# Routing seams of a two-layer block: held products re-counted, drain transposes regrouped, router rows moved ahead of statistics

**Trace summary.** One profiled execution on the slowest core, in us unless ns is written; L12 is line 12 of the kernel. 1 busy time (PEld: TensorE's weight loads), 2 busy tenths in 40 slices (PEclk: granted clock), 3 DMA queues, 4 the chain that ended last, 5 costly groups with the idle time before them and its releaser, 6 DMA issues. The chain is left out here.

```text
span 521.1 us, 11603 instructions
## 1 busy us (share of the span) xinstructions
PE 438.5 (84%) x3048; PEld 383.8 (74%) x3048; DVE 380.0 (73%) x1501; ACT 337.9 (65%) x934; POOL 288.5 (55%) x329
## 2 busy tenths in 40 slices
PE   2689994879999996889988999998974598999991
PEld 1579883869999985666766777775763497999891
DVE  5799985737767631699999799999898564766661
ACT  1468872137767724998985999997783106777660
POOL 4764441067530024888886688886561017677762
PEclk9999996699999997999996999998897589999996
DMA  8942232133431110001110112111001203222210
GB/s 242 305 143 73 70 89 65 1 82 104 117 93 37 38 37 21 10 12 31 31 37 25 31 39 55 31 31 33 20 22 34 27 15 110 73 80 81 72 47 21
DMA packets 45070, 32.42 MB, mean 62 GB/s; under 512 B 13524, under 2 KB 39508, under 8 KB 45012
## 3 DMA queue, kind: packets, MB, share of 16 engines
q1 hardware_dynamic: 39892, 19.11, 13.1%
q0 software_dynamic: 5120, 12.62, 8.9%
HBM read 19.10 MB, written 12.62 MB: 61 GB/s over the span
## 5 line engine op out<-in xcount | busy, mean ns | idle before, releaser
L428 POOL DMA_INDIRECT big<-rows,gidx x64 | 61.2, 957 | 55.8 <-DVE gidx L1153 28.7
L633 PE MATMUL bank<-X,w 128*128 x624 | 83.1, 276 | 1.7 <-ACT X L837 1.5
L643 PE MATMUL bank<-WE,hT 128*128 x624 | 83.2, 276 | 1.6 <-ACT hT L850 0.5
L633 PEld LDWEIGHTS bank<-X,w 128*128 128x128 f32 x624 | 75.8, 192 | 3.2 <-issue 3.2
L643 PEld LDWEIGHTS bank<-WE,hT 128*128 128x128 f32 x624 | 75.9, 192 | 3.0 <-issue 3.0
L672 PE MATMUL bank<-xbT,WB 128*128 128x256 f32 x224 | 64.1, 423 | 7.0 <-ACT iq L891 6.5
L1182 DVE TENSOR_SCALAR hT<-bank,w 128x128 f32<-128x128 f32 x156 | 47.6, 347 | 25.0 <-PE bank L633 12.0
L842 ACT ACTIVATE w<-WE 128x644 f32 x78 | 57.2, 734 | 2.1 <-DVE big L1194 1.1
L672 PEld LDWEIGHTS bank<-xbT,WB 128*128 128x128 f32 x224 | 43.8, 210 | 18.5 <-ACT iq L891 11.7
L448 POOL DMA_INDIRECT X<-x,pidx x32 | 31.6, 988 | 44.9 <-DMA x<-big 37.4
L850 ACT ACTIVATE hT<-bank,w 128x128 f32<-128x128 f32 x156 | 48.4, 365 | 9.1 <-PE bank L633 9.1
(11 more groups left out here) (164 smaller groups left out, 1025.9 us busy)
## 6 DMA issues: line engine op xcount, KB each, us to landing
WE<-w_experts SPq DMA_DIRECT2D x2, 2048.0 KB, 11.4
rows<-xf SPq DMA_DIRECT2D x32, 128.0 KB, 2.1
rows<-X SPq DMA_DIRECT2D x32, 128.0 KB, 2.4
X<-x SPq DMA_DIRECT2D x4, 512.0 KB, 6.8
x<-big SPq DMA_DIRECT2D x32, 64.0 KB, 1.5
big<-rows,gidx POOLq DMA_INDIRECT x64, 2.8
WB<-w_idx SPq DMA_DIRECT2D x1, 640.0 KB, 5.3
WE<-b SPq DMA_DIRECT2D x1, 512.0 KB, 12.5
```

Of the source, the lines that this page charges most:

```text
L428: pool.indirect_dma_start(xg[:, j, :], None, rows_dram[n], bass.IndirectOffsetOnAxis(ap=gidx[:, j:j + 1], axis=0)).then_inc(f["g"][j % G_R ...
L633: mm = pe.matmul(bank[r + 2 * (k // 2)][:, k % 2 * P:(k % 2 + 1) * P], w1[st.slot(1, 4)][:, k * P:(k + 1) * P], moving, start=True, stop=True)
L643: mm = pe.matmul(bank[4 + r][:, 0:D], hT[r][:, k, :], WE[:, bass.ds(expert[(s - 2) % EXPERTS], 1), W2_AT + k * D:W2_AT + (k + 1) * D].rear ...
```

**Old kernel.**

| | us |
|---|---|
| median of 3 runs | 522.06 (520.95 to 523.09) |
| profiled execution, its own time | 522.93 |
| span of its trace | 521.1 |

**Task.**

```python
x = x + attn_a(layernorm(x))      # 4 heads of 32: k = softmax over tokens; out = q (k^T v) w_out + b + input
x = x + ffn(layernorm(x))
x = x + attn_b(layernorm(x))      # index scores from 4 relu heads, top 32 keys a query kept, softmax, V, w_o
x = x + ffn(layernorm(x))

def ffn(xt):                      # xt: 4096 tokens x 128
    logits = xt @ Wr + br                                  # 8 experts
    probs = softmax(logits); gate = max(probs); idx = argmax(probs)
    h1 = relu(einsum('th,ehf->etf', xt, W1) + b1)          # 128 -> 512
    ye = einsum('etf,efh->eth', h1, W2) + b2
    y = einsum('te,eth->th', one_hot(idx), ye) * gate
```

**Modification.**

- Stage a, VectorE: the normalisation that writes `xf` moves from behind the next batch's input normalisation to the front of the step, ahead of the batch statistics (`spread`) and of `Gs`.
- End of stage a, TensorE and ScalarE: in the last steps the transposes of `xf` and the router use banks 6 and 2 in turn (`late`), with waits one batch looser (`spare`), the transpose ahead of the router; 3 held products stand before each.
- The first 24 tiles' routing differences and exponentials are placed inside the last steps of both stages, and so are some choices and gates.
- Held products: 16 new ones ahead of the rank products; 32 become 22 ahead of the slot products, 28 behind them. Ahead of stage b 60 become 44, then a wait for the first gathered batch and 14 more.
- `shifts` of batch 0 comes before the statistics of batch 1.
- End of stage b: 26 and 5 held products in step B + 1, 16 in B + 2, 3 in B + 3.
- GpSimd's rotation in stage b gets one more wait, for `xf` of three batches before.

```diff
 ROW = 2 * D + 1
 NEG = -3.0e38
-KEEP_ROUTE, KEEP_GATHER = 32, 60
+KEEP_SLOTS, KEEP_ROUTE, KEEP_RANK, KEEP_GATHER, KEEP_STATS = 22, 28, 16, 44, 14
 AHEAD = 8
...
             return bass.ds(b * C, C)
+        def late(b):
+
+            return bank[2] if isinstance(b, int) and b >= B - 3 and b % 2 else bank[6]
+
         def loaded(engine, table, at, count, top):
...
                 b, r = s, s % 2
                 if b < B:
+                    after(pool, tails[1]["xf"], b - 2)
                     pool.wait_ge(b_["pje"], 8 * b + 7)
...
         @block.tensor
         def _(pe):
-            def router(n, b, r, where):
+            def router(n, b, r, where, spare=0):
                 t = tails[n]
                 pe.wait_ge(t["xfT"], b + 1)
-                after(pe, t["lg"], b)
+                after(pe, t["lg"], b - spare)
                 for c in range(C):
...
                     pe.transpose(where, ident, ident)
-            def turn_xf(n, b, r, where):
+            def turn_xf(n, b, r, where, spare=0):
                 t = tails[n]
                 pe.wait_ge(t["xf"], b + 1)
-                after(pe, t["xfT"], b)
-                after(pe, t["lg"], b)
+                after(pe, t["xfT"], b - spare)
+                after(pe, t["lg"], b - spare)
                 for c in range(C):
...
                 if st.base == 6:
                     pe.wait_ge(ld_w, 80)
+                if st.base >= B + 2:
+                    if st.on(5, B):
+                        keep_clock(3, bank[1][:, 0:P])
+                        turn_xf(0, st.item(5), st.slot(5, 2), late(st.item(5)), 1)
                 if st.on(6, B):
-                    router(0, st.item(6), st.slot(6, 2), bank[6][:, S:S + C * E])
+                    router(0, st.item(6), st.slot(6, 2), late(st.item(6))[:, S:S + C * E],
+                           int(st.base >= B + 4))
                 if st.on(0, B):
...
                     after(pe, a_Hs, p)
                     pe.matmul(bank[7][:, 0:D], WA[:, 0:D], Gs[q][:, :], start=True, stop=True).then_inc(a_H, 1)
-                if st.on(5, B):
+                if st.on(5, B) and st.base < B + 2:
                     turn_xf(0, st.item(5), st.slot(5, 2), bank[6])
...
             def route_tensor(n):
+                keep_clock(KEEP_RANK, bank[1][:, 0:P])
                 pe.wait_ge(rt["rank"], n + 1)
...
                     pe.matmul(bank[3][:, 0:D], bv_rep[:, :], WB[:, 7 * D:8 * D], start=True, stop=True)
                     pe.matmul(bank[4][:, 0:D], WB[:, 8 * D:9 * D], WB[:, 7 * D:8 * D], start=True, stop=True).then_inc(b_["wvo"], 1)
-                keep_clock(KEEP_ROUTE, bank[2][:, 0:P])
+                keep_clock(KEEP_SLOTS, bank[2][:, 0:P])
                 pe.wait_ge(rt["part"], n + 1)
...
             pe.wait_ge(b_["vo"], 2)
             keep_clock(KEEP_GATHER, bank[4][:, 0:P])
+            pe.wait_ge(b_["x"][0], 16 * C)
+            keep_clock(KEEP_STATS, bank[4][:, 0:P])
             def turn_rows(b, r):
...
                             mm.then_inc(b_["idx"], 1)
+                if st.base == B + 3:
+                    keep_clock(3, bank[2][:, 0:P])
                 if st.on(4, B):
...
                     project(1)
                     project(2)
+                if st.base == B + 1:
+                    keep_clock(26, bank[2][:, 0:P])
                 if st.on(2, B):
...
                     mm.then_inc(b_["pj"], 1)
                     index_scores(0)
+                if st.base == B + 1:
+                    keep_clock(5, bank[2][:, 0:P])
                 if st.on(2, B):
...
                 if st.on(-1, B):
                     turn_rows(st.item(-1), st.slot(-1, 2))
+                if st.base == B + 2:
+                    keep_clock(16, bank[2][:, 0:P])
                 if st.on(3, B):
...
                 act.wait_ge(t["R"], b + 1)
                 act.activation(logits[:, tiles(b), :], where.rearrange("p (c e) -> p c e", c=C), ACT.Copy).then_inc(t["lg"], 1)
+
+            def route_exp(n, k):
+                lo, hi = ((0, EARLY), (EARLY, T))[k]
+                act.wait_ge(rt["sub"], 2 * n + k + 1)
+                act.activation(r_b[:, lo:hi, :], r_a[:, lo:hi, :], ACT.Exp).then_inc(rt["exp"], 1)
...
                     after(act, a_ctx, p - 1)
                     act.activation(ek[q][:, :, :], bank[5][:, 0:S].rearrange("p (c d) -> p c d", c=C), ACT.Copy).then_inc(a_ek, 1)
+                if st.on(5, B) and st.base >= B + 2:
+                    xf_out(0, st.item(5), st.slot(5, 2), late(st.item(5))[:, 0:S])
                 if st.on(6, B):
-                    logits_out(0, st.item(6), bank[6][:, S:S + C * E])
+                    logits_out(0, st.item(6), late(st.item(6))[:, S:S + C * E])
+                if st.base == B + 2:
+                    route_exp(0, 0)
                 if st.on(1, B):
...
                     act.activation(va[r][:, :, :], bank[1][:, 0:S].rearrange("p (c d) -> p c d", c=C),
                                    ACT.Copy).then_inc(a_va, 1)
-                if st.on(5, B):
+                if st.on(5, B) and st.base < B + 2:
                     xf_out(0, st.item(5), st.slot(5, 2), bank[6][:, 0:S])
             act.activation(bv_rep[:, :], ones, ACT.Copy, scale=COL[:, 9:10]).then_inc(b_["row"], 1)
-
-            def route_exp(n, k):
-                lo, hi = ((0, EARLY), (EARLY, T))[k]
-                act.wait_ge(rt["sub"], 2 * n + k + 1)
-                act.activation(r_b[:, lo:hi, :], r_a[:, lo:hi, :], ACT.Exp).then_inc(rt["exp"], 1)
...
                                            bias=w1[st.slot(1, 4)][:, B1_AT + k:B1_AT + k + 1]).then_inc(f["hA"], 1)
-            route_exp(0, 0)
             route_exp(0, 1)
...
                     after(act, b_["PV"], C * (p - 1))
                     act.activation(prT[q][:, :, :], bank[4][:, :].rearrange("p (c k) -> p c k", c=C), ACT.Copy).then_inc(b_["prT"], 1)
+                if st.base == B + 1:
+                    route_exp(1, 0)
                 if st.on(0, B):
...
                         act.activation(pen[:, c, :], wk[m][:, c, :], ACT.Identity, scale=-1.0,
                                        bias=far[:, :]).then_inc(b_["pen"], 1)
-                if st.base == B + 1:
-                    route_exp(1, 0)
             route_exp(1, 1)
...
                     after(dve, a_Gs, p - 1)
                     dve.reciprocal(einv[q][:, :], esum[st.slot(2, 4)][:, :]).then_inc(a_einv, 1)
+                if st.on(4, B):
+                    n, m = st.item(4), st.slot(4, 2)
+                    after(dve, tails[0]["store"][m], 32 * st.lap(4, 2))
+                    after(dve, tails[0]["T"], n - 1)
+                    normalise(tails[0], "xf", lambda c: one_tile(n, c), xf[m], mv3, rs3, n, m)
                 if st.on(3, B):
...
                 if st.on(-1, B):
                     twice_normal(st.item(-1), st.slot(-1, 2))
-                if st.on(4, B):
-                    n, m = st.item(4), st.slot(4, 2)
-                    after(dve, tails[0]["store"][m], 32 * st.lap(4, 2))
-                    after(dve, tails[0]["T"], n - 1)
-                    normalise(tails[0], "xf", lambda c: one_tile(n, c), xf[m], mv3, rs3, n, m)
                 if st.on(1, B):
...
                     after(dve, a_G, p - 1)
                     dve.tensor_tensor(cm[q][:, :], bank[3][:, 0:D], const("blocks"), ALU.mult).then_inc(a_cm, 1)
+                if st.base == B + 1:
+                    dve.wait_ge(ld_wb, 48)
+                    dve.wait_ge(rt["exp0"], 1)
+                    route_differences(0, 0)
                 if st.on(2, B):
...
                         dve.scalar_tensor_tensor(acc, yb[r][:, :], gm[r][:, :], acc, ALU.mult, ALU.add).then_inc(f["y"], 1)
-            dve.wait_ge(ld_wb, 48)
-            dve.wait_ge(rt["exp0"], 1)
-            route_differences(0, 0)
             route_choices(0, 0)
...
                 spread_x2(Step(u))
                 aggregate_both(Step(u))
-            shifts(Step(0), 0)
+                if u == -2:
+                    shifts(Step(0), 0)
             for st in (Step(s) for s in range(B + 3)):
...
                     if i == 0 and st.on(3, B):
                         xf_b(st)
+                    if i == 0 and st.base == B + 1:
+                        route_differences(1, 0)
                     if i == 0 and st.on(-1, B):
...
                             dve.match_replace(wk[r][:, c, :], m8[:, c, :], wk[r][:, c, :], NEG).then_inc(b_["v"], 1)
                     beside(i)
-                if st.base == B:
-                    route_differences(1, 0)
                 if st.base == B + 1:
                     route_choices(1, 0)
+                if st.base == B + 2:
                     route_gates(1, 0)
```

**Effect.** New time over old: 0.9667, so faster.

The changed kernel takes 504.98 us (median of 10 runs, 501.62 to 505.62) against 520.93 us for the kernel before in the same comparison (10 runs, 519.05 to 525.73). The ratio is 0.9667, with a 95% interval of 0.9636 to 0.9698: 3.3% faster, 16.0 us. The profiled executions took 522.93 us before and 503.15 us after (spans 521.1 and 501.2 us), so the two traces lie 19.9 us apart, some more than the medians.

A forecast was written before the change was run, and what follows sets the result against it. At three seams nothing is saturated: short VectorE, ScalarE and TensorE operations run in sequence while TensorE mostly waits at a low clock. Gains of 6 + 3 + 4 less 1.5 make 11.5 us, so 510.5 us; range 505.5 to 517.

The forecast's parts named there:

- the one on stage b: Stage b's steady steps: should stay as they were, since GpSimd's new wait is met about 1 us early; no gain counted.
- the early xf in stage a: Stage a: xf ahead of the statistics lies between X and Gs; costs 0.1 us a step, 1.5 us in all.
- the first seam: End of stage a and routing: two-bank drain gains 4.7 us, fewer held products before the slot table 1.4; together 6 us.
- the second seam: Start of stage b: held products near the gather keep the clock up, 2 us; earlier shift 1 us; together 3 us.
- the third seam: End of stage b: faster probability products, differences and gates moved forward, earlier transposes and router, less delayed slot product; 4 us.
- The way to a slower kernel: Stage a grows 0.6 us in 16 steps, held products overrun at low clock, seams give only 6 us: 526 us; slower: 0.03.

**Why the prediction fell short.**

The forecast was 510.5 us with a range down to 505.5; the kernel takes 504.98. The direction was right, the time 5.5 us too high. The step that failed is the one on stage b: the forecast counted nothing for the new wait of GpSimd on VectorE's xf, and that wait is the largest single cause of the gain. Put alone into the old kernel it gave 9.3 us; taken alone out of the new one it cost 7.3 us.

**Missed: one wait on GpSimd is the largest single gain.** The prediction said that stage b's steps should stay, and called the new wait harmless because it is met about 1 us early. For most steps that is so: in eight of the thirteen that have both, xf ended 1.1 us ahead of GpSimd's first multiply. In fourteen of the sixteen steps the pair of operations that writes xf took 0.6 us at most. But in two steps the multiply came right behind a gather, and the second xf operation was caught behind GpSimd's two multiplies: it took 3.17 us instead of 0.33 and ended 0.1 us after the second multiply. TensorE idled for 2.26 us in the first of them, and in the steps behind the two its granted clock was 0.71 and 0.74 instead of 1.00. Together the steps from the first to the 15th attention result took 166.66 us, and 154.80 with the change: 11.9 us of the 19.9 between the two traces. That this is the wait, and no held product, is shown from both sides. With the wait alone the old kernel went from 521.91 to 512.60 us (ratio 0.9821, 0.9731 to 0.9911), and the new kernel without it took 512.28 us (ratio to the old kernel 0.9813, 0.9742 to 0.9884) against 504.98 (0.9667, 0.9636 to 0.9698). With a wait for an xf long done, the old kernel kept both stalls and took 521.60 us in its one run.

The Trainium skill, page "SBUF — State Buffer", section "SBUF: two separate sides", states that VectorE and GpSimd share one pair of SBUF ports as an exclusive lock, held for a whole instruction, against VectorE instructions in a two-port mode or, where the GpSimd instruction reads SBUF, with two SBUF inputs, and that the loser blocks fully. The trace agrees in kind: a full stop that ends with a GpSimd multiply, here the second of two in a row. The same section of the Trainium skill states that whichever starts first gets the pair; if the recorded starts gave that order, xf would have passed first. By the records the caught xf started at 272.7 us and GpSimd's multiply at 273.30, and xf should have ended at about 273.05, so here the order of the recorded starts doesn't tell who gets through. GpSimd's gather was under way from 272.32 us, before xf; but it lay the same way beside xf in the kernels with the wait, where xf took its 0.33 us, so the gather alone doesn't hold xf up. What the runs show is that a semaphore which lets GpSimd's multiply go only once xf is done prevents the stall, although by the records the multiply starts no later behind the gather's start (0.98 us without the wait, 0.96 with it). That the shared ports are what xf is caught on, and at what moment GpSimd takes them, was not measured apart and stays open.

**Mis-sized: the early xf in stage a.** It was taken as 0.1 us a step, 1.5 us in all; the last X came 4.2 us later, and with xf put back it came 4.1 us earlier again, the kernel then taking 500.08 us. In the middle of the stage the estimate was right: four steps took 15.27 us instead of 14.74, 0.13 us each. The term left out the last three steps, where VectorE has little else to do and the path from one result X over the statistics, `Gs` and the two products behind it (`H`, `Hs`) to the next X is the whole step. There nothing hides the xf: 4.00, 3.33 and 3.40 us instead of 3.32, 2.89 and 2.85, 1.7 us. In the first of them xf also waited 0.59 us for GpSimd's reciprocal deviation. Another 1.5 us arose in the second and third step; two runs of the old stage a, which differed from the old kernel only in stage b's wait, were 1.1 and 1.3 us longer in these two steps as well, so it isn't settled that the order did it.

**Right in size: the first seam.** Forecast 6 us for the end of stage a and the routing behind it, 4.7 from the drain with two banks and 1.4 from fewer held products. (The times that the forecast gives for the two, 90.01 to 85 and 100.44 to 98.7, would make 5.0 and 1.7.) Measured from the last result X to the scan of the ranks 4.2 with the early xf and 4.9 with xf in its old place (11.84 to 7.64 and 6.91 us), and from the scan to the gather indices 1.2 and 1.8 (12.54 to 11.36 and 10.73 us). Batches no longer wait for one another's logits, and the first 24 tiles' chain runs while the last xf is transposed.

**Right in size: the second seam.** Forecast 3 us for the start of stage b, 2 from a clock kept up by held products and 1 from the earlier shift; measured 3.2 us from the first gather to the first score sum: the 14 projections took 3.62 instead of 5.50 us, and the way from the first batch's statistics to its normalised rows took 2.23 us (194.34 to 196.57) instead of 3.20 (195.17 to 198.37), as the shift now stands ahead of the second batch's statistics. The 44 and 14 held products left TensorE idle for 1.39 us twice instead of 3.90 us at once, and its granted clock stayed 1.00.

**Right in size: the third seam.** Forecast 4 us for the end of stage b, measured 3.9: 2.1 up to the last attention result and 1.8 from there to the indices. The probability products took 1.16 us where 1.15 was said. No run took the several edits of a seam apart, so what each of them gave is read from the traces and not shown.

**Feared, and hardly seen.** The way to a slower kernel was that steps of stage a grow by 0.6 us and held products run past what they wait for. The held products do so in one place, the 16 ahead of the ranks, 0.63 us at the low clock. Growth of that size came in the last three steps alone, with 0.4 to 0.7 us, apart from the unsettled second and third.

In sum, by the two traces: 12.5 us at the seams against a forecast of 13, 4.2 lost in stage a against 1.5, and 11.9 from a stall that the old trace held and the forecast overlooked (the other stretches, -0.5 and 0.2). That the time lies only 0.5 us outside the range is partly luck: without the wait the change gave 9.6 us (521.91 to 512.28), less than the 11.5 forecast, and the wait more than made up for it. The medians give 16.0 us, 3.9 less than the two traces: the profiled run of the kernel before was slower than its median (522.93 against 520.93), that after faster (503.15 against 504.98).

**What to carry to other kernels.**

Before pricing a new wait between two engines, list the duration and the interval of the same instruction over all steps, not over one: a steady loop that has two steps of 14.8 us among steps of 11 holds something that a wait can remove, even one that seems always met. Where VectorE and GpSimd both work from SBUF, a semaphore that orders a short VectorE operation ahead of a long GpSimd one can be worth far more than it costs: here 7 to 9 us. In this kernel a piece of work that was moved forward to be ready early cost more than it gave, because it then lay between the end of one step and the start of the next, most of all in the drain, where nothing hides it.

**What the runs showed of the hardware.**

- A VectorE `tensor_scalar` of 128x128 f32 between SBUF tiles took 3.17 us instead of 0.33 when GpSimd's f32 multiplies of 128x512 followed a gather in its queue, though its record starts 0.6 us before theirs. With the same alignment and a GpSimd wait for it, 0.33 us. A `scalar_tensor_tensor` of 128x2 was caught the same way, for 2.84 us instead of 0.15. Once xf was caught (1.45 us) though the multiply came 1.13 us after GpSimd's last work and not behind a gather. VectorE is counted as busy throughout (14.10 of 14.79 us), so its busy share hides the stall; it shows in the duration alone.
- A longer stop of the same look lies near the start of all six traces and is untouched by the change. In the kernel before, GpSimd writes its index tables in three `iota` instructions back to back, and VectorE's operation of 128x8 takes 4.32 us, where the other three of its line take about 0.17. In the other five traces it takes 4.73 to 4.74 us. In every one it ends 0.03 us after the last `iota` does. Five more VectorE instructions have recorded starts from 11.51 to 12.06 us and end between 15.76 and 15.83, so a recorded start doesn't say that the instruction is getting on. What this stop costs the kernel was not tested.

```profile
10.34 4.17 POOL L387 IOTA slot_tab<- 128x4096 bf16 x1
14.48 1.12 POOL L389 IOTA tile_tab<- 128x1024 bf16 x1
...
11.43 4.32 DVE L1010 TENSOR_SCALAR v<-mv 128x8 f32<-128x8 f32 x1
```

- The same kind of operation (xa and xf in stage a) varied between 0.6 and 1.1 us for a pair; in the kernel before a pair at 51.47 us took 1.01 us beside a GpSimd operation.
- After the same stall at the fourth step TensorE's granted clock in the next step was 0.71 in one execution (13.66 us), 0.80 in another (12.51 us) and 0.94 in a third (10.64 us).
